# Two-layer edge-message kernel: bases of the first blocks by a load of their own, layer-0 node tiles spread to the end of the loop, the accumulator cleared by ScalarE

### What is the reference?

```python
dst = jnp.minimum((6250 * uniform(200000) ** 2.0).astype(jnp.int32), 49999)   # then src, dst sorted by dst
# layer 0
ss, vv = (s[src], v[src])
out0 = C0 * (ss * e0 @ W1 + dot * INV3 @ W2)              # out1: three such products
m_agg = jax.ops.segment_sum(m, dst, num_segments=n)
x = _layernorm(x + (x + relu(linear(m_agg))))
# layer 1
h = relu(edge_length_embedded @ W_fc1 * s1) * gain ;  w = h @ W_fc2 * s2
l = linear(x) * a ;  y0 = l0[edge_src]                    # m0..m3: w, y and e0, e1 multiplied
s = segment_sum(m, edge_dst) * inv
x = _layernorm(x + (si(x) + 0.5 * linear(s)))
```

### Which lines change?

1. The first 24 blocks get their bases from a small load of their own (`dst_soon`), a store and a read back; only behind these does SyncE's queue issue the loads of all of `dst` and the rest of `rel`. The bases of the other blocks (`find_bases`) are found by VectorE in block 3 and used from block 11 on (`rest_relative`).
2. Layer 0's node tiles: 34 every five blocks, then tiles 0 and 1 and the rest every four; 48 in the loop and one after it (`NODE_AT`, `LASTS`). The steps of a tile's chain lie one block later from the transposes on.
3. `acc` is cleared for layer 1 by ScalarE in the loop, tile by tile (44 tiles, `CLEAR_AT`); the last five by one GpSimd memset of 3200 columns. Gone are a DMA of zeros (fifth 0), memsets of two fifths on VectorE and of one on GpSimd, and a ScalarE pass over one fifth between the layers.
4. Before the first gather of layer 1 GpSimd waits for the `y` stores alone, no longer for those of `pre`.
5. Heavy tiles: operands are built one block ahead, with three `code_hot` buffers. A width per chunk (`WIDE`) is introduced; all ten are 4, as before.
6. Of the first clearing of `acc`, the last fifth but one moves from VectorE to ScalarE.

```diff
-NODE_AT = [RB - 6 - 5 * (NE - 1 - n) for n in range(NE)]
+FEW, GAP = 36, RB - 5 - 4 * (NT - 2 - 36 + FRONT)
+ORDER = list(range(FRONT, FEW)) + list(range(FRONT)) + list(range(FEW, NT - 1))
+NODE_AT = [GAP - 4 - 5 * (FEW - 1 - FRONT - n) if n < FEW - FRONT else RB - 5 - 4 * (NT - 2 - n) for n in range(NT - 1)]
+CLEARED = 44
+CLEAR_AT = {b: [] for b in range(RB)}
+for n, t in sorted(enumerate(ORDER), key=lambda m: NODE_AT[m[0]]):
+    if t < CLEARED:
+        CLEAR_AT[next(b for b in range(max(HEAVY_END, NODE_AT[n] + 2), RB) if len(CLEAR_AT[b]) < 2)].append(t)
...
-        LAST = list(range(NE, NT))
+        LASTS = (list(range(NT - 1, NT)), list(range(NE, NT)))
... SyncE, start
+                sp.dma_start(dst_soon.bitcast(I32), a["dst"][HT * P:HT * P + SHORT * BE]...).then_inc(dst_soon_loaded, 16)
+                sp.dma_start(rel[:, HT:SOON].bitcast(I32), a["dst_tiles"][:, HT:SOON]).then_inc(rel_soon_loaded, 16)
+                sp.dma_start(sh[:, HT:SOON], a["sh"][:, HT:SOON]).then_inc(sh_soon_loaded, 16)
+                sp.wait_ge(soon_found, 2)
+                sp.dma_start(soon_dram.rearrange("(p o) -> p o", o=1), soon_mins_i).then_inc(soon_stored, 16)
+                sp.wait_ge(soon_stored, 16)
+                sp.dma_start(soon_b, soon_dram...to_broadcast([P, SHORT])).then_inc(soon_loaded, 16)
+                sp.dma_start(soon_row, soon_dram.rearrange("(o b) -> o b", o=1)).then_inc(soon_loaded, 16)
                 sp.dma_start(dst_rows.bitcast(I32), a["dst"]...).then_inc(dst_loaded, 16)
                 sp.dma_start(dst_front.bitcast(I32), a["dst"][0:HT * P]...).then_inc(dst_loaded, 16)
-                sp.dma_start(rel[:].bitcast(I32), a["dst_tiles"]).then_inc(rel_loaded, 16)
-                sp.dma_start(sh[:, HT:SOON], a["sh"][:, HT:SOON]).then_inc(sh_soon_loaded, 16)
+                sp.dma_start(rel[:, 0:HT].bitcast(I32), a["dst_tiles"][:, 0:HT]).then_inc(rel_loaded, 16)
+                sp.dma_start(rel[:, SOON:].bitcast(I32), a["dst_tiles"][:, SOON:]).then_inc(rel_loaded, 16)
... GpSimd, between the layers
-                pool.wait_ge(nodes0.staged, NT)
-                nodes0.all_stored(pool, NT)
                 found = load_flags(pool)
+                pool.wait_ge(nodes0.staged, NT)
+                pool.memset(acc_rows[:, 5 * P * CLEARED:], 0.0).then_inc(zeroed1, 1)
+                pool.wait_ge(nodes0.y_stored, 16 * NT)
-                pool.memset(fifths[:, 4, :], 0.0).then_inc(zeroed1, 1)
... ScalarE
+                    for t in CLEAR_AT[b]:
+                        act.wait_ge(nodes0.staged, ORDER.index(t) + 1)
+                        if b >= HEAVY_END:
+                            act.wait_ge(chunk_added, len(CHUNKS))
+                        act.activation(in_tiles(acc_rows[:, 5 * P * t:5 * P * (t + 1)]), zeros_over(5), ACT.Copy).then_inc(cleared, 1)
-                act.dma_start(in_tiles(fifths[:, 0, :]), zeros_over(NT)).then_inc(zeroed1_dma, 16)
-                act.activation(in_tiles(fifths[:, 1, :]), zeros_over(NT), ACT.Copy).then_inc(zeroed1, 1)
... VectorE
-                relative(HB, HB + U).then_inc(rel_found, 1)
+                dve.wait_ge(dst_soon_loaded, 16)
+                dve.tensor_reduce(soon_mins, dst_soon.bitcast(I32), AX.X, ALU.min).then_inc(soon_found, 1)
+                dve.wait_ge(soon_found, 1)
+                dve.tensor_scalar(soon_mins_i, soon_mins, float(PLACE[1] - W), None, ALU.min).then_inc(soon_found, 1)
+                dve.memset(fifths[:, 4, 0:HALF], 0.0).then_inc(acc_zeroed, 1)
+                dve.wait_ge(rel_soon_loaded, 16)
+                dve.wait_ge(soon_loaded, 32)
+                relative(HB, HB + SHORT, soon_b, HB).then_inc(rel_found, 1)
+                    for t in PLAN["tiles"][b + 1]:
+                        if t >= 3:
+                            dve.wait_ge(pairs_used, t - 2)
+                        n = NH * CHUNKS[PLAN["group_of"][t][3]][4]
+                        dve.tensor_tensor(code_hot[t % 3][:, 0:n], iota_c[:, 0:n], code_t[:, t:t + 1].to_broadcast([P, n]), ALU.is_equal)...
+                    if b == 3:
+                        find_bases()
-                for part in (2, 3):
-                    dve.memset(fifths[:, part, :], 0.0)
```

More of the change, by code:

```diff
@@ L57 @@
 RN = U * BE * NB // RP
-HI = 17
-HT = HI * U * K
+HT = 306
 HB = HT // K
+LIST0 = HT // H
 RB = BLOCKS - HB
@@ L76 @@
 SUM_SCALE = float(0.5 / np.sqrt(MUL0 + MUL1) / np.sqrt(16.0) / np.sqrt(NR))
+FRONT = 2
+SHORT = 24
 HN = -(-NH * 4 * CN // 5)
-PLACE = (NPAD - HN, NPAD - 2 * HN, 2 * P)
+PLACE = (NPAD - HN, NPAD - 2 * HN, FRONT * P)
 EDGES = (0, 96, 138, 168, 198, 222, 240, 258, 276, 294, 306)
 GROUPED = (4, 3, 2, 2, 1, 1, 1, 1, 1, 1)
+WIDE = (4, 4, 4, 4, 4, 4, 4, 4, 4, 4)
 HOMES = (0, 1, 0, 1, 0, 1, 0, 2, 0, 2)
-CHUNKS = [(lo, min(hi, HT), g, p) for lo, hi, g, p in zip(EDGES, EDGES[1:], GROUPED, HOMES) if lo < HT]
-ORDER = list(range(2, 37)) + [0, 1] + list(range(37, NE))
-NODE_AT = [RB - 6 - 5 * (NE - 1 - n) for n in range(NE)]
+CHUNKS = list(zip(EDGES, EDGES[1:], GROUPED, HOMES, WIDE))
+FEW, GAP = 36, RB - 5 - 4 * (NT - 2 - 36 + FRONT)
+ORDER = list(range(FRONT, FEW)) + list(range(FRONT)) + list(range(FEW, NT - 1))
+NODE_AT = [GAP - 4 - 5 * (FEW - 1 - FRONT - n) if n < FEW - FRONT else RB - 5 - 4 * (NT - 2 - n) for n in range(NT - 1)]
+THIRD = -(-(FRONT * P + HN) // P) - FRONT
 LATE0, LATE1 = 10, 21
@@ L93, in heavy_plan @@
 def heavy_plan():
-    plan = dict(tiles={b: [] for b in range(RB + 1)}, groups={b: [] for b in range(RB + 1)}, pieces={}, copied={}, turned={}, chunk_added={},
+    plan = dict(tiles={b: [] for b in range(RB + 2)}, groups={b: [] for b in range(RB + 2)}, pieces={}, copied={}, turned={}, chunk_added={},
                 zeroed={}, closed_by=[], group_of=[], span=[])
-    free_at, fin_at, b, credit, g = [0, 0, NODE_AT[9] + 6], 0, HEAVY_AT, 0.0, 0
-    for k, (lo, hi, size, place) in enumerate(CHUNKS):
+    free_at, fin_at, b, credit, g = [0, 0, NODE_AT[THIRD - 1] + 6], 0, HEAVY_AT, 0.0, 0
+    for k, (lo, hi, size, place, _) in enumerate(CHUNKS):
         b = max(b, free_at[place])
@@ L120, in heavy_plan @@
         free_at[place], fin_at = last + 4, last + 4
-        assert last + 3 <= (FREE0, FREE1, NODE_AT[35])[place] and last + 3 < NODE_AT[35]
+        assert last + 3 <= (FREE0, FREE1, RB)[place] and last + 3 < NODE_AT[FEW - FRONT]
     return plan
@@ L150, in build @@
         ident = sb("ident", [P, P])
-        base_row = sb("base_row", [1, BLOCKS], I32)
+        rows_of = sb("rows_of", [2 * W + 1, BLOCKS], I32)
+        base_row, shifts, places = rows_of[0:1, :], rows_of[W:W + 1, 0:GROUPS], rows_of[2 * W:2 * W + 1, 0:len(CHUNKS)]
+        soon_row = rows_of[2 * W:2 * W + 1, P:P + SHORT]
         flags = sb("flags", [1, 3], I32)
@@ L254, in load_place @@
             _, values = nc.values_load_multi_w_load_instructions(
-                places[0:1, k:k + 1], engines=[DVE], min_val=0, max_val=2 * P - CN,
-                skip_runtime_bounds_check_because="the chunks' bases are held to 0 .. 2 P - CN")
+                places[0:1, k:k + 1], engines=[DVE], min_val=0, max_val=FRONT * P - CN,
+                skip_runtime_bounds_check_because="the chunks' bases are held to 0 .. FRONT P - CN")
             return values[0]
@@ L716, in build, with staggered @@
         nodes0, nodes1 = Node("nodes0", 0), Node("nodes1", 1)
-        LAST = list(range(NE, NT))
+        LASTS = (list(range(NT - 1, NT)), list(range(NE, NT)))
         last_loaded = [sem("last_x_loaded"), sem("last_pre_loaded")]
-        def staggered(engine, *steps):
-            for m in range(len(LAST) + len(steps) - 1):
+        def staggered(engine, tiles, *steps):
+            for m in range(len(tiles) + len(steps) - 1):
                 for behind, step in enumerate(steps):
-                    if 0 <= m - behind < len(LAST):
-                        step(engine, LAST[m - behind], m - behind)
+                    if 0 <= m - behind < len(tiles):
+                        step(engine, tiles[m - behind], m - behind)
         dst_loaded, rel_loaded, tables_loaded, weights_loaded, places_loaded = (
@@ L785, in build @@
         h0 = used[0]
-        dist, lo_hot = carve(P), [carve(P) for _ in range(2)]
-        code_hot = [carve(GC) for _ in range(2)]
+        lo_hot = [carve(P) for _ in range(2)]
+        code_hot = [carve(GC) for _ in range(3)]
         assert used[0] <= prod0 + 2 * K * ZW
@@ L858, in rows_in, with node_out @@
                     sp.dma_start(X[n % 3][:, 0:hi - lo, :], a["x"][lo * P:hi * P].rearrange("(h l) d -> l h d", l=P)).then_inc(rows_loaded[n % 3], 16)
-                for b in range(RB + 2):
+                def node_out(n):
+                    nodes0.store(sp, n, at=ORDER[n])
+                for b in range(RB):
                     for n, at in enumerate(PIECE_AT):
@@ L876, in _ @@
                             radial_out(n)
+                found = load_flags(sp)
+                is_far, late, _ = found
                 for s in range(U):
```

(74 more changed lines are left out.)

213 lines of the change are left out of this document (111 added, 102 removed).

### What did one profiled run look like?

The page is one execution under the profiler, slowest core; times in us unless marked ns, Lnnn a source line. Parts: engine busy times, 40 slices in busy tenths (PEclk is TensorE's granted clock), DMA queues, the critical chain, the costliest instruction groups (busy, mean ns, idle before and its releaser), DMA issues.

```text
span 3669.7 us, 103643 instructions
## 1 busy us (share of the span) xinstructions
PE 3261.0 (89%) x36530; PEld 2871.9 (78%) x36530; DVE 2242.8 (61%) x5922; ACT 1201.6 (33%) x3130; POOL 2724.5 (74%) x2840
## 2 busy tenths in 40 slices
PE   4888999899899977667999999999999999999998
PEld 3877888888888866556777777777888888888887
DVE  5555555666666644445666666666666666666665
ACT  3666666655655421111111111111222222222222
POOL 5777777677777777776777777777777777777775
PEclk7999999999999987777999999999999999999999
DMA  4333444445555543333332232223333333333332
GB/s 115 80 80 86 116 117 116 110 124 134 132 136 135 139 123 92 92 81 95 78 78 78 78 78 78 78 78 78 84 85 85 85 85 85 86 87 86 85 85 69
DMA packets 389876, 349.83 MB, mean 95 GB/s; under 512 B 156058, under 2 KB 343823, under 8 KB 389424
## 3 DMA queue, kind: packets, MB, share of 16 engines
q0 software_dynamic: 135648, 231.69, 24.1%
q1 hardware_dynamic: 245111, 111.43, 11.7%
q10 hardware_dynamic: 8880, 3.57, 0.4%
HBM read 319.09 MB, written 24.07 MB: 94 GB/s over the span
## 4 chain that ended last, share of the span: by engine, by line
POOL 45%; issue 24%; PE 21%; DMA 5%; DVE 2%; ACT 2%; POOLq 1%; DVEq 1%; SPq 0%; ACTq 0%
POOL work L316 45%; PE psum_all L370 4%; PE psum_all L1174 4%; PE psum_all L1193 3%; PE psum_all L1180 3%; PE psum_all L374 3%; DMA work<-y_dram,idx 2%; DMA work<-in_x,idx 1%; PE psum_all L499 1%; PE psum_all L381 1%; ACT acc L273 1%; ACT work L1047 1%; DVE work L360 1%; DMA acc<-in_dst 1%; PE psum_all L377 0%
## 5 line engine op out<-in xcount | busy, mean ns | idle before, releaser
L316 POOL DMA_INDIRECT work<-y_dram,idx x1566 | 1491.1, 952 | 477.0 <-issue 431.6
L316 POOL DMA_INDIRECT work<-in_x,idx x1260 | 1225.7, 973 | 415.6 <-issue 367.0
L370 PE MATMUL psum_all<-work 128*128 128x128 f32 x5652 | 871.8, 292 | 329.8 <-DMA work<-in_x,idx 150.0
L370 PEld LDWEIGHTS psum_all<-work 128*128 128x128 f32 x5652 | 750.2, 198 | 469.8 <-DVE work L360 175.8
L1127 ACT ACTIVATE work<-psum_all 100x384 f32<-100x384 f32 x522 | 255.1, 489 | 1294.5 <-PE psum_all L1241 1227.2
L1261 PE MATMUL psum_all<-fc,work 100*128 100x192 f32 x3132 | 651.8, 345 | 0.0
L356 DVE TENSOR_TENSOR work<-psum_all,work 128x384 f32<-128x384 f32 x522 | 291.0, 558 | 587.3 <-DMA work<-y_dram,idx 585.8
L394 DVE TENSOR_TENSOR acc<-acc,psum_all 128x160 f32 x942 | 413.5, 439 | 310.7 <-PE psum_all L374 254.4
L330 DVE TENSOR_TENSOR work<-work,sh 128x384 f32<-128x384 f32 x942 | 526.9, 559 | 84.9
L1261 PEld LDWEIGHTS psum_all<-fc,work 100*128 100x128 f32 x3132 | 497.1, 190 | 91.1 <-issue 91.0
L1047 ACT ACTIVATE work<-work,sh 128x128 f32<-128x128 f32 x1224 | 391.3, 390 | 163.3 <-PE psum_all L1180 156.8
(11 more groups left out here) (130 smaller groups left out, 2553.4 us busy)
## 6 DMA issues: line engine op xcount, KB each, us to landing
work<-in_x SPq DMA_DIRECT2D x120, 320.0 KB
work<-y_dram,idx POOLq DMA_INDIRECT x1566
work<-in_x,idx POOLq DMA_INDIRECT x1260
rad_dram<-work SPq DMA_DIRECT2D x261, 45.0 KB
work<-rad_dram SPq DMA_DIRECT2D x522, 22.5 KB
work<-rad_dram SPq DMA_DIRECT2D x522, 15.0 KB
work<-rad_dram SPq DMA_DIRECT2D x522, 7.5 KB
work<-in_radial SPq DMA_DIRECT2D x87, 90.0 KB
```

The lines of the kernel that those rows point to most:

```text
L316: pool.indirect_dma_start(gat[q][:, k, :], None, table, bass.IndirectOffsetOnAxis(idx[h][:, t:t + 1], 0)).then_inc(landed[q], 16)
L370: pe.matmul(bank[0].rearrange("p (j n) -> p j n", j=4), rows[:, k, 0:P], hots[:, k, 1:5, :], start=(k == 0), stop=(k == K - 1))
```

### What were the times without the change?

| | |
|---|---|
| median of 3 | 3687.82 us (3685.33 to 3690.42) |
| profiled execution | 3671.46 us, span 3669.7 us |
| GpSimd (POOL) busy | 2724.5 us, 74% |
| TensorE (PE) busy | 3261.0 us, 89% |
| VectorE (DVE) busy | 2242.8 us, 61% |
| ScalarE (ACT) busy | 1201.6 us, 33% |

### What was expected?

The prediction took GpSimd's gathers to bound both layers, with only their stops counting: +5 us at the start, -5 us in the loop, -16 and -2 us between the layers, sum -18 us, giving 3670 us, range 3655 to 3685.

### Did it help?

The edit hardly moved the run time (-0.34%).

| | before | after | ratio |
|---|---|---|---|
| median of the timed runs | 3688.26 us | 3677.10 us (3665.11 to 3679.56) | 0.9966, 95% interval 0.9955 to 0.9976 |
| profiled execution | 3671.46 us, span 3669.7 us | 3665.11 us, span 3663.3 us | |
| GpSimd busy | 2724.5 us | 2727.2 us | |
| ScalarE busy | 1201.6 us | 1227.2 us | |

The account below looks back on a forecast made before the run.

Parts of the forecast that it names:

- 18 us there: Between the layers: -16 us for gathers starting earlier and -2 us for the zeros' DMA no longer delaying stores.
- 16 us from where the first gather could start: Between the layers: gathers start at about 1666 instead of 1678.51 us, plus 3 us from VectorE's memset gone; together -16 us.
- further 2 us for the DMA of zeros: Between the layers: -2 us because the zeros' DMA no longer delays the stores.
- +5 us: At the start: early bases buy nothing and the index refill comes later, +5 us, 0 to +9 possible.
- `dst` issued 6 to 7 us later: At the start, SyncE's queue: with the small load ahead, `dst` is issued 6 to 7 us later.
- -5 us: In layer 0's loop: operands built a block ahead let TensorE lag less, -5 us, 0 to -12 possible.
- the likeliest case, 3670 us: Whole kernel: the sum of -18 us gives 3670 us, with chance 0.80 for faster.

### Why was the prediction right, and where a step of it was not?

**What bounds.** The prediction said that the gathers bound both layers and that only the places count where their stream stops. That held. The change took 11.2 us by the medians (3688.26 to 3677.10 us), and the times of the gathers in the two traces account for 12.0 us: +9.8 us at the start, -6.5 us in layer 0's loop, -16.0 us between the layers, +0.7 us at the end. This leaves out layer 1's own gathers, which the change does not touch and which took 5.6 us longer in the changed kernel's trace (1968.2 against 1962.6 us); of five other kernels with the same layer-1 loop four took 1959.9 to 1963.5 us for it and one 1969.8 us.

**The main cause.** It is the shorter stop between the layers, and most of that is the clearing of the accumulator. From layer 0's last gather to layer 1's second the kernel before took 39.4 us and the changed one 23.4 us, 16.0 us less. The prediction had 18 us there. With the accumulator cleared between the layers again, and all else of the change kept, this stop was 33.8 us, and the kernel took 3669.9 us against 3673.2 us for the kernel before on that chip (ratio 0.9990 instead of 0.9966, 9 us of the gain gone). So 10.4 us come from clearing it in the loop. The three ways of clearing were put back together; how the 10.4 us divide is read from the trace:
- GpSimd's memset of 5.32 us stood between the wait and the first gather; now one of 2.76 us is over before the wait ends. That is 5.5 us with its issue.
- From the issue of the last `y` store to GpSimd's release it was 6.35 us beside the DMA of zeros (1664.48 to 1670.83 us) and is 3.0 us without it: 3.35 us.
- The first gather took 2.6 us there and 0.95 us without the clearing: 1.6 us.

The other 5.6 us are what the kernel before had on top of that. From the last add to the last tile's `y` store it took 13.5 us with two tiles left and 11.1 us with one. From that store to GpSimd's memset it took 8.55 us with the wait for `pre` and 6.35 us without. And its first gather took 1.5 us more (4.10 against 2.58 us). Against these three its last add came 0.5 us sooner after the last gather. One tile less and no wait for `pre` were not taken back one at a time.

The prediction counted 16 us from where the first gather could start: the lone tile's `y` store where the first of the two had stood, the gather 3 to 4 us behind it, and a first gather of normal length. That step was right: the store came 19.2 us after layer 0's last gather, the first of the two had come 19.0 us after it, and the gather followed after 3.0 us. But it gave one tile less and the wait for `pre` as the reason, and did not name GpSimd's memset, whose 5.5 us lie inside that count. Its further 2 us for the DMA of zeros were counted twice, since a gather 3 to 4 us behind the store is already one without that DMA. The total was nearly right and its split was not.

**The start, mis-sized.** The prediction gave +5 us, although its own estimate had `dst` issued 6 to 7 us later. It was issued at 9.13 us instead of 1.67 us, 7.5 us later, and then needed 23.6 us instead of 19.4 us until VectorE could read it; from there to the gathers' restart it was 22.7 us instead of 24.6 us. Together +9.8 us. The mechanism was the one foretold: TensorE's first block came at 16.3 us instead of 32.9 us and was worth nothing, since the gathers stop after the 18th for a refill of the index list which stands in SyncE's queue behind the bases' store. With the old start alone put back, the gathers restarted 6.2 us earlier, layer 0's loop took the same time (1591.9 against 1591.4 us), and the ratio to the kernel before fell from 0.9966 to 0.9934; that is about 12 us, more than these 6.2 us account for. With the first two refills moved ahead of the bases' store and the new start kept, the gathers restarted 19.3 us earlier and the ratio fell to 0.9908. In this order of the queue the new start is a loss. Whether it beats the old start once the refill is early was not tried.

**The loop, right size, wrong reason.** The prediction gave -5 us, because heavy operands built a block ahead would let TensorE lag less. From the 19th gather to layer 0's last it became 6.5 us shorter; late refills fell by 10.0 us, from 14.3 to 4.3 us, and the gathers themselves took 2.9 us more. But with the operands built in their own block again the ratio was 0.9960 (interval 0.9946 to 0.9975) and late refills were 6.0 us: building ahead gives nothing that can be seen here. This step failed; that its size came out was luck.

Nor is it the later steps of the node chain: with these as before, late refills were 1.3 us and the ratio 0.9966. With the clearing outside the loop they were 4.1 us, with the old start 7.0 us. The new places of the node tiles, which all of these kernels share, were not moved alone, but they can hardly be it: 12.9 of the 14.3 us of the kernel before came from 618 to 744 us, and its first node tile was copied from `acc` at 748.6 us and its first load issued at 754.0 us. In that stretch the refills stood behind loads of x pieces, which wait for TensorE's products of the heavy tiles. All of these kernels also have the third buffer for the heavy tiles' one-hots: from 560 to 750 us VectorE's waits at building them were 46.3 us with two buffers and 7.5 us with three and the operands in their own block, and all of TensorE's waits 18.7 and 9.5 us. That the third buffer keeps TensorE close to the gathers, and so the refills on time, fits these numbers, and it would mean that TensorE did lag less, but not by building ahead. It was not taken out alone, so the cause stays open.

**The range.** 3655 to 3685 us held 3677.1 us. It missed the likeliest case, 3670 us, by 7 us, of which nearly 5 us are the start's and 2 us those counted twice between the layers.

### What carries over to other kernels?

- When a stream with a fixed pace bounds a kernel, find what each of its stops waits for, and ask whether the change touches that. Work that becomes ready nearly 17 us earlier gains nothing while the stream stops for something else; what stands ahead of that in an in-order queue is the cost, and moving two small index loads ahead of it took 21 us off the kernel (ratio 0.9908 instead of 0.9966), 19.3 us of which the trace shows at the start.
- Between two stages, look for work of the bounding engine itself behind its wait: a 5.5 us memset can be moved ahead of the wait for nothing, and here a bulk clearing by DMA went with a small store, which everybody waits for, landing 3.35 us later.
- A term of a sum can come out at the right size for a wrong reason; only putting that one part back tells. Before a part is named as the cause of a wait, compare the times: here the node tiles were suspected of waits that were over before the first of them was touched.

### What did the runs show of the hardware that was not expected?

- Small stores beside a large DMA of zeros: from the issue of a `y` tile's store to the wait's end it took 6.35 us with the DMA of zeros (3.2 MB into the accumulator) issued 9 us earlier, and 3.0 us without (2.8 to 3.0 us in all five kernels that have no such DMA). The DMA engines' share was 0.81 from 1655 to 1671 us there, and 0.11 from 1654 to 1668 us in the kernel after.
- At the start, in the kernel with the early refills, the refill that waits for the rows of the first three blocks went out 11.4 us after GpSimd was done with the last of their gathers (14.4 to 25.8 us); the DMA engines' share was 0.80 from 15 to 26 us. Later a block's rows are there sooner: in the kernel after, layer 0's last gather ended at 1648.1 us and its block's matmuls started 3.7 us later, at 1651.8 us, with a share of 0.32 from 1640 to 1655 us.
- The first gather between the layers took 4.10 us in the kernel before and 2.58 us in the one that clears between the layers. Both times it ended 0.93 us after VectorE's memset did (1681.68 and 1677.96 us). But gathers beside VectorE's memset at the start (7.02 to 9.64 us in the kernel after, with 3072 columns instead of 6272) took 0.94 and 0.95 us, so the memset alone does not explain it. The Trainium skill, "SBUF — State Buffer", section "Who interferes with whom", states that a VectorE instruction with at most one SBUF input, outside the two-port modes, does not contend with GpSimd. The gathers at the start agree; the 4.10 us and 2.58 us stay open.
- The same layer-1 loop took 1968 to 1970 us in two traces and 1960 to 1963.5 us in four, with the gathers' DMA queue at 26.0 to 26.5% busy instead of 24.0 to 24.3%. As each kernel was traced once, these runs do not tell whether the execution, the chip or the kernel makes it. A difference of two traces must be freed of this before it is laid to a change.
```profile
1628.00:1643.00 15.00, 8.35 (x104) 5.91 (x97) 5.44 (x17) 3.23 (x9) 3.71 (x2) 0.95 0.24 36
```

```profile
1646.80:1666.00 19.20, 12.76 (x104) 9.22 (x99) 5.34 (x17) 3.24 (x9) 4.05 (x2) 0.59 0.18 28
```

The last block's first six matmuls took 0.91 us in the one and 1.62 us in the other, and the store came 14.9 us after the last gather instead of 19.2 us. TensorE had been idle for 2.34 us before these matmuls in the one and 2.66 us in the other. Why the clock fell in one only is open.
